# The clears of a masked gather go from GpSimd to ScalarE, three tiles ahead

**Profile.** The page is one execution under the profiler, slowest core; times in us unless marked ns, Lnnn a source line. Parts: engine busy times, 40 slices in busy tenths (PEclk is TensorE's granted clock), DMA queues, the critical chain, the costliest instruction groups (busy, mean ns, idle before and its releaser), DMA issues.

```text
span 2648.5 us, 32095 instructions
## 1 busy us (share of the span) xinstructions
PE 1471.9 (56%) x7243; PEld 1037.4 (39%) x7291; DVE 1817.5 (69%) x5263; ACT 1028.4 (39%) x2142; POOL 1739.5 (66%) x1773
## 2 busy tenths in 40 slices
PE   3699999968888882000000000003777777777774
PEld 2588888745555551000000000002444444444442
DVE  6999999958888887776776777771544444444443
ACT  0033323224433442455455554553333333333332
POOL 2167777744444435777777777764777777777774
PEclk9999999979999996555555555556888888888887
DMA  1011111166556551666666666664222333333331
GB/s 48 32 63 66 64 64 64 70 166 172 170 169 179 170 187 62 216 225 234 215 233 234 221 229 225 224 214 126 71 78 82 85 85 89 87 91 90 91 90 53
DMA packets 233869, 353.22 MB, mean 133 GB/s; under 512 B 108403, under 2 KB 166790, under 8 KB 233698
## 3 DMA queue, kind: packets, MB, share of 16 engines
q0 software_dynamic: 65808, 141.45, 17.3%
q10 hardware_dynamic: 48528, 128.10, 12.5%
q1 hardware_dynamic: 119490, 83.20, 12.2%
HBM read 210.72 MB, written 180.54 MB: 148 GB/s over the span
## 4 chain that ended last, share of the span: by engine, by line
PE 36%; issue 19%; DVE 17%; DMA 12%; POOL 11%; ACT 3%; DVEq 1%; SPq 1%; POOLq 0%; ACTq 0%
PE bank L715 6%; DMA layer_all<-d_sorted,node_i 6%; PE bank L626 6%; PE bank L773 4%; PE bank L775 4%; POOL layer_all L520 4%; DMA node_x_all<-x_tab,ends_i 4%; PE bank L754 2%; DVE stats L1241 2%; POOL gathered_all L484 2%; POOL out_dram L493 2%; DVE gathered_all L1147 2%; DVE layer_all L1159 2%; PE bank L726 2%; PE bank L760 2%
## 5 line engine op out<-in xcount | busy, mean ns | idle before, releaser
L520 POOL DMA_INDIRECT layer_all<-d_sorted,node_i x391 | 511.5, 1308 | 163.7 <-issue 93.5
L754 PE MATMUL bank<-ident,gathered_all 128*128 128x128 f32 x392 | 96.2, 427 | 905.2 <-DMA node_x_all<-x_tab,ends_i 905.2
L754 PEld LDWEIGHTS bank<-ident,gathered_all 128*128 128x128 f32 x392 | 77.1, 223 | 919.0 <-DMA node_x_all<-x_tab,ends_i 819.9
L484 POOL DMA_INDIRECT gathered_all<-in_x_dram,ends_i x196 | 196.7, 1004 | 249.5 <-DVE ends_i L1101 196.6
L1315 DVE TENSOR_TENSOR_SCAN layer_all<-same_row,layer_all 128x512 f32<-128x512 f32 x98 | 125.8, 1285 | 284.0 <-ACT layer_all L939 284.0
L484 POOL DMA_INDIRECT node_x_all<-x_tab,ends_i x196 | 243.9, 1244 | 59.7 <-issue 53.0
L476 POOL DMA_INDIRECT sorted<-pay_t,place_i x196 | 193.2, 986 | 88.6 <-issue 83.2
L1222 DVE TENSOR_TENSOR layer_all<-layer_all,bn_scale 128x1280 f32<-128x1280 f32 (+1 forms) x79 | 116.8, 1478 | 196.0 <-DMA layer_all<-d_sorted,node_i 196.0
L484 POOL DMA_INDIRECT gathered_all<-x_tab,ends_i x196 | 188.5, 962 | 93.6 <-issue 62.0
L493 POOL DMA_INDIRECT out_dram<-layer_all,tail_i x196 | 198.2, 1011 | 76.7 <-issue 60.4
L773 PE MATMUL bank<-h_xt,w_dst 128*128 128x512 f32 x392 | 212.8, 626 | 0.0
(11 more groups left out here) (171 smaller groups left out, 3950.1 us busy)
## 6 DMA issues: line engine op xcount, KB each, us to landing
node_x_all<-in_x_dram SPq DMA_DIRECT2D x78, 640.0 KB, 4.0
x_tab<-layer_all ACTq DMA_DIRECT2D x78, 640.0 KB, 3.0
out_dram<-node_x_all ACTq DMA_DIRECT2D x78, 640.0 KB, 4.3
edge<-sorted SPq DMA_DIRECT2D x49, 520.0 KB, 4.3
d_sorted<-layer_all ACTq DMA_DIRECT2D x49, 512.0 KB, 4.7
layer_all<-d_sorted,node_i POOLq DMA_INDIRECT x391, 3.0
sorted<-pay_t,place_i POOLq DMA_INDIRECT x196, 2.5
gathered_all<-in_x_dram,ends_i POOLq DMA_INDIRECT x196, 2.8
```

The costliest lines, as they stand in the source:

```text
L484: pool.indirect_dma_start(out=to[:, g, :], out_offset=None, in_=table, in_offset=bass.IndirectOffsetOnAxis(ap=idx[g], axis=0)).then_inc(do ...
L520: pool.indirect_dma_start(out=node_d[0:rows, s, j, :], out_offset=None, in_=d_sorted, in_offset=bass.IndirectOffsetOnAxis(ap=node_i[0:rows ...
L754: mm = pe.transpose(bank[1 + c][:, g * P:(g + 1) * P], gathered[:, s, g, c * P:(c + 1) * P], ident[:, :])
```

**Starting point.**

- median of 3 runs: 2659.79 us (2657.22 to 2662.59)
- span of the profiled execution: 2648.5 us
- busy over the span: VectorE, GpSimd, TensorE, ScalarE: 1817.5, 1739.5, 1471.9, 1028.4 us
- 1100 to 1800 us (node stage): VectorE, GpSimd, ScalarE busy: 510.81, 534.34, 369.88 of 700 us
- the same stretch: DMA share, rate: 0.64, 225 GB/s

**Computes.**

```python
# layer 0 (N = 50000 nodes, E = 25000 edges, D = 256)
filt = silu(rbf @ Wf1 + bf1) @ Wf2 + bf2
agg = segment_sum(x[col] * filt, row, N)
h = silu(agg @ Wu1 + bu1) @ Wu2 + bu2
bn = gamma * (h - mean(h, 0)) * rsqrt(var(h, 0) + 1e-5) + beta
x1 = layernorm(x + (x + bn))
# layer 1
e = relu((x1[dst] - x1[src]) @ theta.T + theta_b + x1[src] @ phi.T + phi_b)
out = layernorm(x1 + where(isfinite(segment_max(e, dst, N)), ..., 0))
```

**Change tried.** GpSimd no longer clears a slot. ScalarE does, as the first stage of its node pipeline, with one activation that multiplies ones by zero; its other three stages get lags three larger. The wait of the clear for the stores of the slot's last tile goes with it. Ahead of the stage ScalarE now waits, as GpSimd does, for the statistics and stores of layer 0, since the slots lie over buffers of that layer.

```diff
             def gather_nodes(t, rows=P, r=R):
                 s = t.slot(SLOTS)
-                wait(pool, nd_out[s], 32 * t.turn(SLOTS))
-                pool.nop(nofuse=True)
-                pool.memset(node_d[0:rows, s, 0:r, :], 0.0).then_inc(nd["cleared"], 1)
                 pool.wait_ge(nd["cleared"], t.n + 1)
                 pool.wait_ge(nd["index"], t.n + 1)
                 pool.nop(nofuse=True)
...
+            act.wait_ge(l0["stats"], NT)
+            for i in range(2):
+                act.wait_ge(l0["stored"][i], 16 * ((NT + 1 - i) // 2))
             act.wait_ge(s_vector, 7)
             act.activation(bn_tmp[:, :], bn_tmp[:, :], ACT.Sqrt).then_inc(s_bn_sd, 1)
 
+
+            def clear_rows(t, rows=P, r=R):
+                s = t.slot(SLOTS)
+                wait(act, nd_out[s], 32 * t.turn(SLOTS))
+                act.activation(node_d[0:rows, s, 0:r, :],
+                               ones[0:rows, :].rearrange("p (a d) -> p a d", a=1).to_broadcast([rows, r, D]),
+                               ACT.Identity, scale=0.0).then_inc(nd["cleared"], 1)
...
-            pipeline(act, NN + 1, SLOTS, [(0, node_stage(roots)), (1, node_stage(norm_rows)), (2, node_stage(store_nodes))])
+            pipeline(act, NN + 1, SLOTS, [(0, node_stage(clear_rows)), (3, node_stage(roots)), (4, node_stage(norm_rows)), (5, node_stage(store_nodes))])
```

**After the run.** New time over old: 0.9542, so faster.

The changed kernel takes 2534.98 us (median of 4 runs, 2532.90 to 2537.95), beside 2658.51 us for the kernel before in the same comparison. The ratio is 0.9542, with a 95% interval of 0.9526 to 0.9558, so it is 123.5 us faster. The profiled execution has a span of 2533.3 us, 115.2 us less than the one before.

What follows compares the result with a forecast made beforehand. The prediction took GpSimd to bound the node stage, before and, by little, after the change. It summed 2659.8 - 92 (clears) + 3 (start) = 2571 us, said 2573 us with a little lost in the ring, range 2550 to 2612.

Steps and rivals of the forecast that it cites:

- GpSimd is the bound of the node stage: Middle of the node stage: one clear and five gathers with gaps fill GpSimd, 9.86 us a tile; VectorE has slack.
- The clear costs 1.16 us a tile, 92 us in all: GpSimd in the node stage: without the clear a tile takes 8.68 us, and 79 tiles save 92 us.
- The gap of 0.86 us ahead of a tile's first gather stays: GpSimd, each tile's first gather: the gap remains about 0.86 us, since the wait and the empty instruction stay.
- The start costs 3 us: Start of the node stage: the first clear waits behind ScalarE's batch-norm square root, an estimated 3 us.
- The ring over ScalarE leaves room by little: Last gather through VectorE and ScalarE to the clear: 17.8 us within two GpSimd tiles, 8.9 us a tile at worst.
- The strongest rival, 2712 us: ScalarE's clear waits for stores landing after normalizations: ring near 21 us, 10.5 us a tile; chance of slower overall 0.07.
- VectorE loses a stall: VectorE in the node stage: its tiny spread operation, 1.70 us beside a clear, no longer stalls; no saving was added.

**Why the prediction was right in direction and wrong in size.**

The prediction was 2573 us, with a range from 2550 to 2612; measured were 2534.98 us, 15 us under its lower end. The direction was right, and 124 us were gained instead of 87.

**GpSimd is the bound of the node stage.** Right for the kernel before: VectorE waited for gathers 136.5 us between 1100 and 1600 us, and GpSimd's clear, gathers and gaps filled that stretch. Zeros written again on GpSimd into an unused tile, with no wait for their end, raised the time of the changed kernel from 2535 to 2590 us. That is 55 us and not the 82 us that 1.18 + 0.16 - 0.30 us a tile come to, because the changed kernel's GpSimd already stood still for 0.24 us a tile behind ScalarE's clears and its gathers became shorter.

**The clear costs 1.16 us a tile, 92 us in all.** The size is right: between 1100 and 1600 us of the kernel before, 51 clears took 60.3 us, 1.18 us each.

**The gap of 0.86 us ahead of a tile's first gather stays, because the wait and the empty instruction stay.** This step failed, and it is the main error. The gap was the price of waiting for a clear that had only just been written. Where the clear is done early it is 0.30 us, as between any two gathers, though the wait and the empty instruction are in place. That is 0.56 us a tile, 44 us in all. The pair of runs that shows it differs in a single wait: with an unused clear added on GpSimd the changed kernel took 2590.1 us, and 2664.9 us once GpSimd also waited for the end of that clear, with the gap behind it going from 0.16 to 0.86 us. In the kernel before, with all clears left on GpSimd and each only moved ahead of the last gather of the tile before, the median was 2567.8 us: 93 us of gain without ScalarE, though not all of it through the wait.

So the main cause of the measured gain is that GpSimd, which bounds the stage, lost per tile both the clear (1.18 us) and the wait for its end (0.56 us more in the gap). Of these 1.74 us, 0.24 us came back as waits for ScalarE's clears, and the gathers were 0.12 us shorter: 1.6 us a tile, 129 us in all. Less 7 us at the start of the stage that is 122 us, beside 123.5 us measured.

The Trainium skill, "GPSIMD Engine Reference", section "2.1 Instruction dispatch", has what lies behind it: completion gates what waits on the instruction's semaphore and does not hold back the next instruction of the same engine. This case's traces agree: the gather followed the unwaited clear after 0.16 us and the waited one after 0.86 us.

**The start costs 3 us.** Too low: the first gather of the stage went out at 1019.15 instead of 1012.05 us, 7.1 us later. The clears stand behind the square root of the batch norm, and the table load of 1.28 us, which before ran at 1007.90 while ScalarE had nothing else to do, now ran after the wait.

**The ring over ScalarE leaves room by little.** The ring is the path from a tile's last gather through VectorE, ScalarE's square root and normalizations and ScalarE's clear to the first gather three tiles on, and it has to fit into two tiles of GpSimd's work. Right that it is close; in half of the tiles it leaves no room at all. At 30 of 61 tiles between 1100 and 1600 us the first gather waited for ScalarE's clear, 0.24 us a tile on average and about 19 us in all. The ring was put at 17.8 us, and one around a late clear measured 17.6 us, but that agreement is luck. The clear was put at its upper bound of 2.55 us and took 1.27 us, while 0.86 us from the end of the clear to the gather and 0.47 us of waiting for a store had no term. With the clears only two tiles ahead the ring sets the pace: 12.4 us a tile and 2854 us, in one run. A clear four tiles ahead was not tried: in ScalarE's order it would wait for a store that only comes behind it.

**The strongest rival, 2712 us, that ScalarE waits out the landing of its own stores.** It did not come about. The store still goes out while the normalizations run, and over 61 clears ScalarE waited 7.8 us for landings in all. Landings have a small part in the late clears: ahead of 12 of the 30 that GpSimd waited for, ScalarE stood still for a landing, 0.47 us in the case shown. The other 18 followed its normalizations at once.

**VectorE loses a stall.** Right, and worth nothing that can be seen. The tiny spread operation that took 1.70 us beside a clear took 0.56 us on average before and takes 0.16 us now. The rows are that clear, and the operation between 1100 and 1600 us of the kernel before and of the changed kernel:

```profile
1617.01 1.18 POOL L515 MEMSET layer_all<- 128x1280 f32 x1
```

```profile
L1249 DVE TENSOR_SCALAR spread<-moment 128x5 f32<-128x5 f32 x51 | 28.5, 558 | 0.0
```

```profile
L1256 DVE TENSOR_SCALAR spread<-moment 128x5 f32<-128x5 f32 x60 | 9.3, 155 | 0.0
```

But VectorE was never the bound: it still waits 82.7 us for gathers. With the unused clear on GpSimd and no wait for it the spread operation took 1514 ns on average, more than in any other kernel, and the time was still 71 us below the kernel before. The Trainium skill, "SBUF — State Buffer", section "SBUF: two separate sides", has VectorE and GpSimd share a pair of ports: a VectorE instruction in a two-port mode or a GpSimd instruction holds it to its end, and the other is blocked. This case's trace agrees in that the spread operation and the clear ended together, at 1618.21 and 1618.19 us; no run changed the mode of the operation.

**What to carry to other kernels.**

On an engine that bounds a stage, an operation followed by a wait for its own end costs its time and the gap behind it; read both from the trace before pricing its removal. Moving the operation one instruction earlier on the same engine can give much of the gain with no work for another engine: here 93 of 124 us. In the profiled run, which gained 80 us, the wait gave 55 us, waits for stores took 24 us back, and shorter gathers gave the rest. When a producer moves to another engine in a ring of slots, the distance ahead is as much part of the change as the engine: three tiles were 124 us faster than before, two tiles 193 us slower. Count in its ring the time from the end of the awaited work to the instruction that waited for it, here 0.86 us.

**What the runs showed of the hardware.**

On GpSimd a gather starts 0.30 us after the end of the gather before it, 0.16 us after the end of a clear that it does not wait for, and 0.86 us after the end of one that it waits for. So part of the 0.30 us seems to be done under the clear; that is a reading of the gaps, not tested by itself. The 0.86 us are the same whether GpSimd wrote the awaited clear or ScalarE did (0.85 to 0.88 us in 30 cases with three tiles ahead and in 40 with two), so they are not a cost of one engine waiting for itself. By these figures they are hidden once the clear ends 0.56 us or more before the gather ahead of it does.

The gathers between 1100 and 1600 us cost GpSimd 1202 to 1321 ns on average in the six kernels, with single ones between 1.0 and 2.3 us. It is worth up to 0.6 us a tile, nearly as much as the wait. What VectorE does at the time goes with it: gathers that overlap VectorE's three 128x1280 operations (scale, sum, shift) by no more than 0.1 us take 1.00 us on average in every kernel, and the others 1.47 us in the kernel before, 1.40 us in the changed one and 1.34 us with the clears one gather earlier. Per tile 3.4, 3.8 and 3.0 gathers are of the slow kind, which gives the 6.6, 6.5 and 6.0 us that five gathers took. That is read from the timelines; no run changed VectorE's work to test it.

Clearing 128x1280 values took 1266 ns on ScalarE and 1182 ns on GpSimd, so the clear itself is no cheaper there.
